# Two attention products in 64x64 quarters of TensorE, and one weight split moved ahead of the router

**Profiler page.** How to read it: one execution, slowest core, us unless ns; L and a number is a source line. 1 busy time by engine, 2 the same in 40 slices (tenths; PEclk the granted TensorE clock), 3 DMA queues, 4 the chain that set the end, 5 groups by cost and what they waited for, 6 DMA issues and landing times.

```text
span 145.1 us, 2788 instructions; the slowest of 8 cores (143.1 to 145.1 us)
## 1 busy us (share of the span) xinstructions
PE 136.0 (94%) x1047; PEld 105.8 (73%) x1047; DVE 100.9 (70%) x185; ACT 69.1 (48%) x125; POOL 65.9 (45%) x83
## 2 busy tenths in 40 slices
PE   6597899999999899999999989999999999999892
PEld 6586577657688688887778766678787787877671
DVE  1536979998556559699999859877675564755533
ACT  4044676966582748476764836433331331331120
POOL 6100186999600008999999996604303123030000
DMA  3698993000000000014246589400000000000002
GB/s 93 195 291 229 307 303 115 2 0 0 5 0 5 0 0 0 8 9 37 48 89 159 125 186 123 100 5 0 0 5 0 0 5 0 0 0 0 5 0 72
DMA packets 9500, 9.13 MB, mean 63 GB/s; under 512 B 1136, under 2 KB 7952, under 8 KB 9488
## 3 DMA queue, kind: packets, MB, share of 16 engines
q1 hardware_dynamic: 9488, 8.97, 25.2%
HBM read 8.69 MB, written 0.28 MB: 62 GB/s over the span
## 4 chain that ended last, share of the span: by engine, by line
PE 40%; POOL 6%; DVE 4%; ACT 3%; issue 2%; POOLq 0%; DVEq 0%
PE psum L1381 6%; PE psum L1150 6%; PE psum L1440 6%; PE psum L1433 6%; POOL k_sums L586 6%; PE psum L1151 5%; PE psum L1152 5%; PE psum L1416 2%; PE psum L1231 1%; ACT phi L665 1%; PE psum L1225 1%; PE psum L1227 1%; PE psum L1226 1%; ACT k_t L761 1%; DVE x_out L1136 1%
## 5 line engine op out<-in xcount | busy, mean ns | idle before, releaser
L596 POOL TENSOR_TENSOR hid_w<-hid,expert_w 128x512 f32<-128x512 f32 x12 | 16.0, 1339 | 29.8 <-DVE hid L1078 17.6
L1042 DVE TENSOR_TENSOR masked<-psum,causal 128x1024 f32<-128x1024 f32 x8 | 9.8, 1225 | 9.0 <-PE psum L1381 9.0
L778 ACT ACTIVATE hid_high<-hid_w 128x512 fp32r<-128x512 f32 x12 | 7.6, 630 | 13.1 <-POOL hid_w L596 11.1
L497 POOL CAST w_high<-w_raw 128x512 fp32r<-128x512 f32 x9 | 5.5, 612 | 15.9 <-DVE pick L982 15.9
L499 POOL TENSOR_TENSOR w_low<-w_raw,w_high 128x512 fp32r<-128x512 f32 x9 | 11.6, 1292 | 0.7
L890 DVE SCALAR_TENSOR_TENSOR arg<-half_norm,psum 128x512 f32<-128x512 f32 x16 | 11.0, 686 | 1.1
L1078 DVE TENSOR_TENSOR hid<-psum,silu 128x512 f32<-128x512 f32 x12 | 8.1, 684 | 4.9 <-ACT silu L697 3.6
L665 ACT ACTIVATE phi<-arg 128x512 f32<-128x512 f32 x16 | 9.9, 628 | 3.1 <-DVE arg L890 3.1
L697 ACT ACTIVATE silu<-psum 128x512 f32<-128x512 f32 x12 | 7.1, 598 | 8.8 <-PE psum L1152 8.1
L555 POOL TENSOR_TENSOR phi_sum<-phi_sum,phi 128x512 f32<-128x512 f32 x8 | 10.2, 1291 | 1.9 <-ACT phi L665 1.9
L880 DVE TENSOR_REDUCE half_norm<-sq 128x8 f32<-128x512 f32 x16 | 10.8, 677 | 0.3 <-ACT sq L655 0.2
(11 more groups left out here) (187 smaller groups left out, 345.7 us busy)
## 6 DMA issues: line engine op xcount, KB each, us to landing
w_raw<-w SPq DMA_DIRECT2D x3, 768.0 KB, 11.3
expert_w<-gate_rows SPq DMA_DIRECT2D x8, 256.0 KB, 10.0
expert_w<-gate_rows SPq DMA_DIRECT2D x8, 128.0 KB, 10.1
wk_rows<-wk SPq DMA_DIRECT2D x2, 256.0 KB, 4.9
wq_rows<-wq SPq DMA_DIRECT2D x1, 512.0 KB, 6.3
wq_raw<-wq_t SPq DMA_DIRECT2D x2, 256.0 KB, 8.0
wv_full<-wv_t SPq DMA_DIRECT2D x2, 256.0 KB, 8.1
wo_raw<-wo_t SPq DMA_DIRECT2D x1, 448.0 KB, 12.8
```

The source lines that it names most:

```text
L596: nc.gpsimd.tensor_tensor(hid_w[:, n % 2, :], hid[:, n % 2, :], expert_w[:, n, :], ALU.mult).then_inc(weighted, 1)
```

**Starting point.**

| what | value |
|---|---|
| time, median of 3 runs | 148.29 us (147.21 to 148.35) |
| the profiled execution, its own time | 146.88 us |
| its span in the profile, slowest core | 145.1 us |
| granted TensorE clock, every core | 1.0 |
| TensorE busy | 136.0 us, 94% of the span |
| VectorE, ScalarE, GpSimd busy | 70%, 48%, 45% |
| start to start of two 512-column matmuls in the pair loop | 0.23 us |

**Computes.**

```python
def attn(x):                                   # x: layer norm of the input
    q, k, v = heads(x @ wq.T), heads(x @ wk.T), heads(x @ wv.T)
    phi_q, phi_k = phi(q), phi(k)              # exp(proj - norm)/sqrt(M)
    kv_cumsum = cumsum(einsum('bhnm,bhnd->bhnmd', phi_k, v), axis=2)
    k_cumsum = cumsum(phi_k, axis=2)
    out = einsum('bhnm,bhnmd->bhnd', phi_q, kv_cumsum)
    z = 1.0 / (einsum('bhnm,bhnm->bhn', phi_q, k_cumsum) + 1e-06)
    return (out * z[..., None]).transpose(0, 2, 1, 3).reshape(b, n, H * D) @ wo.T + bo

def ffn(x):
    w, idx = top_k(x @ Wr, 2); w = softmax(w)
    comb = sum(w[:, :, None] * one_hot(idx, 8), axis=1)
    y = einsum('neh,ehc->nec', silu(einsum('nc,ech->neh', x, W1)) * einsum('nc,ech->neh', x, W3), W2)
    return einsum('nec,ne->nc', y, comb)

out = x + attn(layernorm(x)) + ffn(layernorm(x))
```

**Patch.** Scores: each 128x128 tile of a head is made in two products of 64 keys each, and the order of the four products of a tile (two heads, two key halves) goes through four 64x64 quarters of the array. State products: for odd token tiles the two heads of a pair swap places in the result, so that four products (two heads of an even and an odd tile) take four different quarters; even tiles go to one bank, odd tiles to another, 256 columns of each. The value products go to the same places. The last pair is left as it was, but its state products now come ahead of the projection of the pair before. Since the halves of odd tiles are swapped, the output projection uses a copy of `wo` with its row halves swapped for them, made by four transfers within SBUF, and has three matmuls of 256 columns for even tiles and three for odd ones. Both output banks now serve every pair, so a pair's state products wait for `att_low` of the pair before. `up(4)` and `turn_den()` come before `down(0)`, a few banks move, four late tiles share the place of `expert_w`. GpSimd splits the first expert weight (`w1`) ahead of its wait for `gate_done`.

```diff
-        H, G, Y, SCORES, OUT, REC = 0, 1, 2, slice(3, 5), (5, 7), 6
+        H, G, Y, SCORES, OUT, REC = 0, 1, 2, slice(3, 5), (5, 6), 7
         ONES = 1
-        DEN, DEN_TURNED = REC, SCORES.start
-        REC_TURNED = DEN
+        DEN, DEN_TURNED = Y, SCORES.start
+        REC_TURNED = REC
 
         def up_banks(n):
 
-            return {0: (H, bank_of(("g", 0))), 1: (SCORES.start, SCORES.start + 1), 2: OUT, 4: OUT, 6: OUT}.get(n, (H, G))
-
-        LAST_OUT, LAST, Y_TURNED = (OUT[1], OUT[0]), (SCORES.start, SCORES.start + 1), (H, G)
+            return {0: (H, bank_of(("g", 0))), 1: (SCORES.start, SCORES.start + 1), 2: (OUT[0], REC), 4: OUT, 6: OUT}.get(n, (H, G))
+
+        out_by_parity = psum[:, OUT[0]:OUT[1] + 1, 0:SPAN // 2]
+
+        def by_parity(part, pair):
+
+            return part[:, pair % 2, :].rearrange("p (e n) -> p e n", e=2)
+
+        LAST_OUT, LAST, Y_TURNED = (H, REC), (SCORES.start, SCORES.start + 1), (OUT[0], G)
...
+            sp.wait_ge(wo_low_ready, 1)
+            sp.wait_ge(phi_ready, UNITS)
+            sp.wait_ge(q_norm_ready, HALVES * OWN)
+            for to, part in ((wo_high_turned, wo_high), (wo_low_turned, wo_low)):
+                for h in range(2):
+                    rows, others = slice(h * HEAD, (h + 1) * HEAD), slice((1 - h) * HEAD, (2 - h) * HEAD)
+                    sp.dma_start(to[rows, :, :].bitcast(F32), part[others, :, :].bitcast(F32)).then_inc(wo_turned_in, 16)
...
+            split(ffn_in[0], w1_raw, w1_low, w1_high, ffn_low_ready, BLOCKS, PIECE)
             pool.wait_ge(gate_done, 1)
-            split(ffn_in[0], w1_raw, w1_low, w1_high, ffn_low_ready, BLOCKS, PIECE)
             split(ffn_in[1], w3_raw, w3_low, w3_high, ffn_low_ready, BLOCKS, PIECE)
...
-                nc.scalar.activation(att_high[:, pair % 2, :], psum[:, OUT[pair % 2], :], ACT.Copy).then_inc(att_high_ready, 1)
+                nc.scalar.activation(by_parity(att_high, pair), out_by_parity, ACT.Copy).then_inc(att_high_ready, 1)
...
-                    for h in range(2):
-                        of_head = slice(h * HEAD, (h + 1) * HEAD)
-                        last = mm(psum[:, SCORES.start + h, at], k_t[of_head, pair, at], q_t[of_head, pair, at], start=True, stop=True)
+                    for keys in range(0, P, HEAD):
+                        for h in range(2):
+                            of_head = slice(h * HEAD, (h + 1) * HEAD)
+                            last = mm(psum[keys:keys + HEAD, SCORES.start + h, at],
+                                      k_t[of_head, pair, t * P + keys:t * P + keys + HEAD], q_t[of_head, pair, at],
+                                      start=True, stop=True, skip_group_check=True)
                 last.then_inc(score_psum, 1)
...
+                pe.wait_ge(hid_ready, 3)
...
-            def outputs(pair):
-
-                bank = OUT[pair % 2]
+            def outputs(pair, values_alone=False):
+
                 if pair == 0:
 
                     pe.wait_ge(hid_ready, 7)
                     pe.wait_ge(state_ready, OWN)
-                elif pair >= 2:
-                    pe.wait_ge(att_low_ready, pair - 1)
+                elif pair < PAIRS - 1:
+                    pe.wait_ge(att_low_ready, pair)
+
+                def place(t, h):
+
+                    part = (h + t) % 2
+                    at = slice(t // 2 * P, (t // 2 + 1) * P)
+                    return psum[part * HEAD:(part + 1) * HEAD, OUT[t % 2], at]
...
                 if pair < PAIRS - 1:
                     for t in range(OWN):
-                        read_state(t, bank, t == 0)
+                        for h in range(2):
+                            rows = slice(h * HEAD, (h + 1) * HEAD)
+                            mm(place(t, h), state[rows, t, pair * HEAD:(pair + 1) * HEAD], q_t[rows, pair, t * P:(t + 1) * P],
+                               start=(t < 2), stop=False, skip_group_check=True)
                     pe.wait_ge(masked_ready, pair + 1)
                     for t in range(OWN):
-                        last = add_values(t, bank)
+                        for h in range(2):
+                            last = mm(place(t, h), v_own[:, t, (2 * pair + h) * HEAD:(2 * pair + h + 1) * HEAD],
+                                      masked[:, pair % 2, h, t, :], start=False, stop=True, skip_group_check=True)
                     last.then_inc(out_psum, 1)
-                else:
-
-                    pe.wait_ge(att_low_ready, pair)
+                elif not values_alone:
+
+                    pe.wait_ge(hid_ready, BLOCKS)
                     for t in range(OWN):
                         read_state(t, LAST_OUT[t // (OWN // 2)], t % (OWN // 2) == 0)
+                else:
                     pe.wait_ge(masked_ready, pair + 1)
...
-                add_to_y(wo_high[:, pair, :], wo_low[:, pair, :], att_high[:, pair % 2, :],
-                         att_low[:, pair % 2, :]).then_inc(wo_done, 1)
+                if pair == 0:
+                    pe.wait_ge(wo_turned_in, 16 * 4)
+                y_begun[0] += 1
+                begin, end = y_begun[0] == 1, y_begun[0] == Y_ADDS
+                assert not begin
+                for odd, (w_high, w_low) in enumerate(((wo_high, wo_low), (wo_high_turned, wo_low_turned))):
+                    y = psum[:, Y, :].rearrange("p (a e n) -> p a e n", e=2, n=P)[:, :, odd, :]
+                    high_part, low_part = (by_parity(part, pair)[:, odd, :].rearrange("p (a n) -> p a n", n=P)
+                                           for part in (att_high, att_low))
+                    last = three(y, w_high[:, pair, :], w_low[:, pair, :], high_part, low_part, begin=False, end=end and odd == 1)
+                last.then_inc(wo_done, 1)
...
+            up(4)
+            turn_den()
             down(0)
-            turn_den()
-            up(4)
             up(5)
...
+            outputs(PAIRS - 1)
             output_projection(PAIRS - 2)
-            outputs(PAIRS - 1)
+            outputs(PAIRS - 1, values_alone=True)
```

More of the change, by code:

```diff
@@ L137, in linear_attention_plus_moe @@
         making.close()
+        finishing = ExitStack()
+        att_last = sb("att_last", [P, SPAN], while_in=finishing)
+        y_t = sb("y_t", [P, SPAN], while_in=finishing)
+        x_y = sb("x_y", [P, OWN, DIM], while_in=finishing)
+        x_out = sb("x_out", [P, OWN, DIM], while_in=finishing)
+        finishing.close()
         expert_w = sb("expert_w", [P, BLOCKS, SPAN])
@@ L150, in linear_attention_plus_moe @@
         att_low = sb("att_low", [P, 2, SPAN], F32R)
[L151 to L154, removed]
+        wo_low_turned = sb("wo_low_turned", [P, PAIRS - 1, DIM], F32R)
+        wo_high_turned = sb("wo_high_turned", [P, PAIRS - 1, DIM], F32R)
         psum = ctx.enter_context(nc.psum_tensor("psum", [P, 8, HALF], F32))
@@ L200, in linear_attention_plus_moe @@
         ffn_low_ready, wo_low_ready = sem("ffn_low_ready"), sem("wo_low_ready")
+        wo_turned_in = sem("wo_turned_in")
         raw_psum = sem("raw_psum")
@@ L1069, in att_lower @@
                     dve.wait_ge(wo_done, pair - 1)
-                nc.vector.tensor_tensor(att_low[:, pair % 2, :], psum[:, OUT[pair % 2], :], att_high[:, pair % 2, :].bitcast(F32),
+                nc.vector.tensor_tensor(by_parity(att_low, pair), out_by_parity, by_parity(att_high, pair).bitcast(F32),
                                         ALU.subtract).then_inc(att_low_ready, 1)
```

**Outcome.** Run time went down by 3.6%.

The changed kernel is faster: 143.95 us median (142.16 to 145.95) against 148.32 us (147.21 to 148.49) for the kernel before on the same chip. The ratio is 0.9637, 95% interval 0.9569 to 0.9705, which is 142.9 us beside 148.3; two of its four runs were disturbed and only the others stand in the ratio. The profiled execution took 142.16 us (before: 146.88 us), 4.7 us less. The forecast was 144.9 us, so the direction held and the gain was sized too small.

The account below looks back on a forecast made before the run. The prediction took TensorE to bound the kernel from about 85 to 140 us. Its terms, -3.3 + 0.2 + 0.3 - 0.5 - 0.1 = -3.4 us, gave 144.9 us, range 143.3 to 147.2.

Parts of the forecast that it names:

- State products, forecast -3.3 us: Pair loop on TensorE: a pair's 16 instructions at 34 ns fall from 1.02 to about 0.55 us, saving 3.3 us over seven pairs.
- Scores, forecast no gain: Pair loop on TensorE: twice the instructions, 32 at 34 ns, again take 1.09 us per pair, so nothing is gained.
- the feared case of quarters that still run two at a time: Pair loop: doubled score instructions cost 8.7 us, state products save nothing, about 156.5 us; any slower kernel had chance 0.08.
- Projection and value products, forecast +0.2 and +0.3 us: Pair loop: six 256-column matmuls replacing three of 512 cost 0.2 us; value products visiting a column half twice running cost 0.3 us.
- The end, forecast -0.5 us: End of the loop: the last pair's state products fill the 0.52 us wait for att_low, saving 0.5 us.
- The earlier weight split, forecast -0.1 us: Ahead of the pair loop: GpSimd is freed sooner, worth about 0.1 us, which VectorE may lose to a busier GpSimd.
- The wait feared from one pair of output banks: Pair loop: an added wait on att_low, but with at least 2.5 us of TensorE work lying ahead of it.
- the forecast's proviso that no new wait opens: TensorE, about 85 to 140 us: savings or additions move the end one for one, as long as no new wait opens.

**Why the prediction was right in direction and too small.**

**What the gain is made of.** On a core that got its first weights in time the span fell from 143.1 to 138.2 us, 4.9 us, nearly all of it between the first scores and the last value products: 46.59 us before, 41.86 us after. Undoing the parts one by one gave, over that stretch, 2.76 us for the swap that puts the state products into four quarters, 1.43 us for the scores in quarters, and 0.63 us for the new order at the end: 4.82 us together, beside 4.73 us measured for the whole. Read forward, step by step from before to after on that core, the 4.7 us are state products -3.3, scores -1.2, the end -0.6, the projection +0.1 and a new wait ahead of the last expert block +0.3. The main cause is the four quarters of the state products; with the heads of odd tiles put back on the diagonal quarters, same instructions and banks, the state products of a pair took 0.98 us instead of 0.55 us.

**State products, forecast -3.3 us: right.** The forecast took a pair's 16 instructions from 1.02 to 0.55 us. The timeline shows 0.55 us, which over seven pairs is 3.3 us; undoing it cost 2.76 us, as the new wait ahead of the last expert block then went. That the figure was hit so well is partly luck, since two errors cancel in it: in long bursts an instruction in four quarters takes 27 ns, not the 34 ns used, which would make 0.43 us for 16, and some 0.12 us from one group to the next come on top (an estimate, 0.55 less 0.43 us).

**Scores, forecast no gain: the step that failed.** The forecast priced 32 instructions in quarters at 34 ns each, which is the old 1.09 us, and so put the term for the scores at nothing. It was worth 1.2 us of the 4.7. The price was misread: 34 ns was the busy time of the query sum in 32-column strips (64 instructions, 2.2 us) divided by their number, but that time holds two bursts, each with the 0.27 us that one instruction takes from start to end. The kernel before shows it, in its timeline of TensorE:

```profile
83.04 1.74 PE L1392 MATMUL psum<-k_sums,to_head 128*32 128x128 f32 x56
85.18 0.43 PE L1392 MATMUL psum<-k_sums,to_head 128*32 128x128 f32 x8 [0.40 <-POOL k_sums L586]
```

From the first start to the last start of the 56 it is (1.74 - 0.27) / 55 = 27 ns each. The new scores run at the same pace, (1.10 - 0.27) / 31 = 27 ns, where the old ones had (1.16 - 0.27) / 15 = 59 ns for instructions of twice the size. So the feared case of quarters that still run two at a time, which would have doubled the scores' time, did not come about. From the first start of a pair's scores to the last that is 0.89 us brought to 0.83 us.

The larger part was not in the sum at all. Scores in 64x128 halves, followed by state products in 64x64 quarters, change how the array is cut (the shape of the tiles that the products take); scores in quarters do not. The step from scores to state products fell from 1.09 to 0.93 us, and with the scores alone put back in halves it was 1.09 us again, the state products behind them grew from 0.55 to 0.60 us, and a pair took 5.95 instead of 5.73 us. A rival reading, that the longer weight loads of the halves cost this, does not explain another run: with one full-array matmul moved in between scores and state products, loads unchanged and nothing added, a pair took 6.08 us, 0.35 us more for two more changes. How the 1.4 us of the scores divide between loads and cut is not measured apart. The Trainium skill, page "TensorEngine Tiling (Array Packing)", section Key Properties, says that changing the tiling mode drains TensorE while changing only the tile does not; the traces agree, with about 0.17 us a change here.

**Projection and value products, forecast +0.2 and +0.3 us: mostly not spent.** The six matmuls of 256 columns start 0.12 us apart, where three of 512 start 0.23 us apart; to the next scores they take 0.81 instead of 0.79 us, about 0.1 us over the loop. The value products take 1.02 us in their new order as in the old one, and as much with the swap undone, so visiting one column half twice in a row cost nothing here.

**The end, forecast -0.5 us: right.** With the old order a wait of 0.53 us for `att_low` was back and the loop was 0.63 us longer.

**The earlier weight split, forecast -0.1 us: the size by luck, the reason wrong.** The forecast held that GpSimd's query products could not start much earlier, as they began at 75.45 us, right behind ScalarE's first `q_t` at 75.32 us. The kernel before shows otherwise:

```profile
70.98 0.60 ACT L632 ACTIVATE q_t<-psum 128x512 f32<-128x512 f32 x1 [0.65 <-PE psum L1231]
75.45 7.19 POOL L586 TENSOR_TENSOR k_sums<-k_sums,q_t 128x512 f32<-128x512 f32 x5
```

ScalarE's first of eight `q_t` was done at 71.58 us, the one at 75.32 us was the fifth, and right up to 75.45 us GpSimd was splitting weights. With the split moved, its query products start 3.4 us earlier (69.92 instead of 73.31 us on the core that was not late). Little of this reaches TensorE: GpSimd's last query product stands behind the weighing of the first hidden block, and that waits 3.64 us for VectorE's `hid`. With the split put back behind the router, the last product started 0.37 us later and the first scores 0.36 us later. The changed kernel as a whole still reached its first scores hardly earlier than the kernel before (90.92 against 90.98 us), because the reordered expert blocks wait 0.75 us for `hid` just behind. That the reordering of the blocks is to blame is argued from this wait; it was not undone alone.

**The wait feared from one pair of output banks** did not appear: TensorE waits for `att_low` nowhere in the changed kernel. The shorter loop opened another, against the forecast's proviso that no new wait opens: ahead of the last expert block TensorE waits for `hid_low`, which puts that block 0.56 us after the spread in place of the usual 0.34 us, and the block takes 0.1 us longer, 0.3 us in all. With the swap undone, and the loop longer by it, this wait was gone (0.33 us).

**What to carry to other kernels.**

Take the price of a short matmul from the first start to the last start of a long burst, not from busy time divided by count, since busy time holds the start to end of one instruction, 0.27 us here, once for every burst. Count the changes of array cut between neighbouring groups of matmuls: scores in quarters, which gave two neighbours the same cut and ran a little faster themselves, were worth 1.4 us here, half as much as packing the state products into four quarters. To pack quarters, spread the instructions evenly over them; the exact order mattered little here, 0.06 us a pair.

**What the runs showed of the hardware that was not expected.**

Sixteen state products sent as eight for two quarters and then eight for the other two took 0.61 us, against 0.55 us in rotation and 0.98 us when all sixteen went to two quarters. At the pace of two quarters the first eight alone would take 0.49 us (an estimate, half of 0.98 us) and the other eight as much again. So instructions for the free quarters started before the earlier ones for the busy quarters were through. The same Key Properties section of the Trainium skill's page "TensorEngine Tiling (Array Packing)" says that tiles work independently of each other; the traces agree.

Query products on VectorE and GpSimd were slower side by side: VectorE's took 1.42 us each beside GpSimd's and 0.69 us without them, GpSimd's 7.21 us for five partly beside VectorE's and 6.32 us ahead of them. The kernel before has the slower pair as well (7.21 us for five, 2.81 us for two).
